# Two-layer graph attention with residual norms on one core: the last graph's second attention by halves of destinations, its normalization and store by quarters of rows

**Trace summary.** How to read it: one execution, slowest core, us unless ns; L and a number is a source line. 1 busy time by engine, 2 the same in 40 slices (tenths; PEclk the granted TensorE clock), 3 DMA queues, 4 the chain that set the end, 5 groups by cost and what they waited for, 6 DMA issues and landing times.

```text
span 949.0 us, 17110 instructions
## 1 busy us (share of the span) xinstructions
PE 885.2 (93%) x5873; PEld 746.4 (79%) x5873; DVE 783.5 (83%) x2170; ACT 741.6 (78%) x1474; POOL 470.4 (50%) x445
## 2 busy tenths in 40 slices
PE   1688989999999999999999999999999999989974
PEld 1456878897978888897888889797888889778863
DVE  4568977998889889888989989888989988788852
ACT  2457978797979889797987889797987879778751
POOL 2016463574656545454745555464654545554611
PEclk9989989999999999999999999999999999999997
DMA  8121001010111111110111111011111000000010
GB/s 248 45 80 55 24 1 45 23 46 3 47 42 45 45 46 46 46 45 2 45 45 46 45 45 46 4 48 41 45 45 45 2 23 2 22 24 1 2 44 23
DMA packets 28677, 37.40 MB, mean 39 GB/s; under 512 B 944, under 2 KB 20016, under 8 KB 28592
## 3 DMA queue, kind: packets, MB, share of 16 engines
q1 hardware_dynamic: 28592, 36.31, 12.0%
HBM read 27.92 MB, written 8.39 MB: 38 GB/s over the span
## 4 chain that ended last, share of the span: by engine, by line
PE 87%; ACT 5%; DVE 3%; DMA 2%; issue 1%; POOL 1%; SPq 0%; ACTq 0%; POOLq 0%; DVEq 0%
PE bank L405 22%; PE bank L309 12%; PE bank L430 12%; PE bank L441 12%; PE bank L350 11%; PE bank L323 6%; PE bank L264 5%; PE bank L417 3%; PE bank L253 1%; PE bank L292 1%; PE bank L334 1%; DVE logit L1576 1%; ACT attn L1051 1%; ACT logit L1100 1%; DMA adj_t<-in_adj_dram 1%
## 5 line engine op out<-in xcount | busy, mean ns | idle before, releaser
L834 POOL TENSOR_TENSOR logit<-logit,mask 128x1024 f32<-128x1024 f32 x160 | 347.7, 2185 | 126.2 <-ACT logit L1100 126.2
L1100 ACT ACTIVATE logit<-bank,xl 128x512 f32<-128x512 f32 x320 | 201.2, 704 | 85.4 <-PE bank L264 85.4
L405 PEld LDWEIGHTS bank<-xl,logit 128*128 128x128 f32 x2048 | 243.9, 192 | 10.8 <-issue 6.2
L405 PE MATMUL bank<-xl,logit 128*128 128x129 f32 x2048 | 250.6, 276 | 0.1
L1564 DVE CUSTOM_DVE_ANT_0 junk<-bank,mask_T 128x512 bf16<-128x512 f32 x320 | 201.7, 686 | 22.1 <-PE bank L264 22.1
L1576 DVE TENSOR_TENSOR logit<-logit,bank 128x1024 f32<-128x1024 f32 x160 | 191.0, 1208 | 6.7 <-PE bank L253 4.4
L350 PE MATMUL bank<-w_t,x1T 128*128 128x258 f32 (+1 forms) x512 | 137.7, 395 | 3.7 <-ACT x1T L1090 3.7
L441 PE MATMUL bank<-xl,logit 128*128 128x257 f32 x512 | 124.0, 387 | 3.6 <-ACT logit L1143 3.6
L309 PE MATMUL bank<-attn,xs 128*128 128x512 f32 x256 | 120.9, 616 | 6.7 <-ACT xs L1060 6.7
L430 PE MATMUL bank<-w_t,hid_T 128*128 128x259 f32 x512 | 124.4, 386 | 0.8 <-ACT hid_T L1170 0.8
L441 PEld LDWEIGHTS bank<-xl,logit 128*128 128x128 f32 x512 | 93.9, 193 | 15.4 <-ACT logit L1143 4.0
(11 more groups left out here) (113 smaller groups left out, 1256.8 us busy)
## 6 DMA issues: line engine op xcount, KB each, us to landing
adj_t<-in_adj_dram SPq DMA_DIRECT2D x16, 1024.0 KB, 5.2
x_t<-in_x_dram SPq DMA_DIRECT2D x16, 512.0 KB, 4.2
out_dram<-out_t SPq DMA_DIRECT2D x16, 512.0 KB, 5.0
w_t<-in_L_gnn_W_dram SPq DMA_DIRECT2D x3, 256.0 KB, 6.3
w_t<-in_L_gnn_W_dram SPq DMA_DIRECT2D x1, 512.0 KB, 5.9
hid_T<-in_L_gnn_a_dram SPq DMA_DIRECT2D x1, 256.0 KB, 5.5
hid_T<-in_L_gnn_att_src_dram SPq DMA_DIRECT2D x1, 256.0 KB, 6.4
hid_T<-in_L_gnn_att_dst_dram SPq DMA_DIRECT2D x1, 256.0 KB, 6.5
```

The source lines that it names most:

```text
L405: last = nc.tensor.matmul(u.bank[:, j * D1:(j + 1) * D1], logit[n][:, k, q * P:(q + 1) * P], xl1[g % 2][:, k, n * D1:(n + 1) * D1], start= ...
L834: nc.gpsimd.tensor_tensor(logit[n][:, b, :], logit[n][:, b, :], mask[g % 4][:, b, :], ALU.add).then_inc(masked_ready[layer], 1)
L1100: last = nc.scalar.activation(logit[n][:, b, :], u.bank[:], ACT.Prelu, bias=a_col(g, n, b), alpha=SLOPE)
```

**Starting point.**

- time, median of 3: 951.34 us (950.70 to 952.26)
- profiled execution, its own time: 950.77 us
- its span in the trace: 949.0 us
- TensorE / weight loads / VectorE / ScalarE / GpSimd busy: 93% / 79% / 83% / 78% / 50%
- mean granted TensorE clock: 0.98
- span from the last projection's bank row (921.0 us) to the end: 28.0 us

**Reference program.**

```python
def gat_layer(x, mask, W, a_src, a_dst, bias, concat):
    B, N, _ = x.shape
    H, F = a_src.shape
    xl = (x @ W).reshape(B, N, H, F)
    asrc = jnp.einsum('bnhf,hf->bnh', xl, a_src)
    adst = jnp.einsum('bnhf,hf->bnh', xl, a_dst)
    e = jax.nn.leaky_relu(asrc[:, :, None, :] + adst[:, None, :, :], NEG_SLOPE)
    e = jnp.where(mask[..., None], e, NEG_INF)
    attn = jax.nn.softmax(e, axis=1)
    out = jnp.einsum('bsdh,bshf->bdhf', attn, xl)
    ...
mask = (adj > 0) | jnp.eye(N, dtype=bool)[None]
h = jax.nn.elu(gat_layer(x, mask, W1, att_src1, att_dst1, b1, concat=True))
h = gat_layer(h, mask, W2, att_src2, att_dst2, b2, concat=False)
...
x = _layernorm(x + _L0_gnn_ref(x, L0_gnn_W, L0_gnn_a, adj), axis=-1)
x = _layernorm(x + _L1_gnn_ref(adj, x, L1_gnn_W1, ...), axis=-1)
```

**Change tried.** For the last graph only, each engine's calls at the end of its closing are replaced by a function `finish`. The leaky logits, the mask, the subtraction and the exponential go by halves of the 512 destinations, each over all four source blocks; the upper bounds' leaky relu is two pieces of one column per half, which read the maxima with the destination scores as bias (the separate GpSimd addition is gone), and its broadcast over a bank is made in two halves, in two banks. The first two blocks of the product wait for the first half, the last two for the second. Behind the product, VectorE takes each block of 128 rows through reciprocal, residual sum, statistics and variance, GpSimd takes the power for that block, VectorE (before: ScalarE) scales it, with the scaling of one block placed after the variance of the next, and each block of 128 rows is stored by itself, 128 KB. The other 15 graphs are untouched.

```diff
@@ (names)
+        last_shift = shift[LAST_BATCH][:, 0, 0, :]
+        half_top = sem("half_top")
@@ (TensorE)
+            def finish(g):
+                for j in range(2):
+                    u = take("c_row", g, LAST, j)
+                    pe.wait_ge(shift_ready[1], nth(1, g, 0) + j)
+                    for b in (2 * j, 2 * j + 1):
+                        last = nc.tensor.transpose(u.bank[:, b * P:(b + 1) * P],
+                                                   last_shift[:, b:b + 1].broadcast_to([P, P]), ident[:])
+                    last.then_inc(u.full, 1)
+                for q in range(NB):
+                    u = take("product2", g, q)
+                    if q % 2 == 0:
+                        pe.wait_ge(exp_ready[1], whole(g, LAST) + q // 2)
+                    for k in range(NB):
+                        last = nc.tensor.matmul(u.bank[:, 0:F + 1], logit[LAST][:, k, q * P:(q + 1) * P],
+                                                xl2[:, k, 0:F1], start=(k == 0), stop=(k == NB - 1))
+                    last.then_inc(u.full, 1)
@@ (TensorE, closing)
-                c_row(15, LAST)
-                product2(15, 0)
...
-                product2(15, 3)
             opening()
             for t in range(FIRST, LAST_STEP):
                 step(t)
             closing()
+            finish(G - 1)
@@ (SyncE)
-                store(t - 6)
-            sp.wait_ge(out_stored, 16 * G)
+                if t - 6 < G - 1:
+                    store(t - 6)
+            for q in range(NB):
+                sp.wait_ge(out_ready, nth(1, G - 1, q))
+                sp.dma_start(out[G - 1, q * P:(q + 1) * P, :], out_t[:, q, :]).then_inc(out_stored, 16)
+            sp.wait_ge(out_stored, 16 * (G - 1 + NB))
@@ (GpSimd)
+            def finish(g):
+                for j in range(2):
+                    d = slice(2 * P * j, 2 * P * (j + 1))
+                    if j == 0:
+                        pool.wait_ge(leaky_ready[1], whole(g, LAST))
+                    else:
+                        ring.emptied(pool, "b_row", g, LAST)
+                    nc.gpsimd.tensor_tensor(logit[LAST][:, :, d], logit[LAST][:, :, d], mask[g % 4][:, :, d],
+                                            ALU.add).then_inc(masked_ready[1], 1)
+                for q in range(NB):
+                    pool.wait_ge(var2_ready, nth(1, g, q))
+                    nc.gpsimd.tensor_tensor(rstd2[:, q:q + 1], var_eps2[:, q:q + 1], minus_half[:, q:q + 1],
+                                            ALU.pow).then_inc(rstd2_ready, 1)
@@ (GpSimd, closing)
-                masked(15, LAST, 0)
-                joints(15, LAST_BATCH)
-                masked(15, LAST, 1)
-                rstd_2(15)
@@ (ScalarE)
+            def finish(g):
+                u = ring.full_for(act, "b_row", g, LAST)
+                ring.filled_too(act, ("product2", g - 1, NB - 1), "b_row", g, LAST)
+                for j in range(2):
+                    d = slice(2 * P * j, 2 * P * (j + 1))
+                    for b in range(NB):
+                        last = nc.scalar.activation(logit[LAST][:, b, d], u.bank[:, d], ACT.Prelu,
+                                                    bias=a_col(g, LAST, b), alpha=SLOPE)
+                    last.then_inc(leaky_ready[1] if j == 0 else u.free, 1)
+                    if j == 0:
+                        act.wait_ge(half_top, 1)
+                    else:
+                        ring.emptied(act, "a_row", g, LAST)
+                    for b in (2 * j, 2 * j + 1):
+                        last = nc.scalar.activation(last_shift[:, b:b + 1], top[:, LAST, b:b + 1], ACT.Prelu,
+                                                    bias=xl2[:, b, F1 + 1:F1 + 2], alpha=SLOPE)
+                    last.then_inc(shift_ready[1], 1)
+                for j in range(2):
+                    d = slice(2 * P * j, 2 * P * (j + 1))
+                    ring.emptied(act, "c_row", g, LAST, j)
+                    nc.scalar.activation(logit[LAST][:, :, d], logit[LAST][:, :, d],
+                                         ACT.Exp).then_inc(exp_ready[1], 1)
@@ (ScalarE, closing)
-                leaky(15, LAST, 0)
-                leaky(15, LAST, 1)
-                shifts(15, LAST_BATCH)
-                expo(15, LAST, 0)
-                expo(15, LAST, 1)
-                normed2(15)
@@ (VectorE)
+            def finish(g):
+                u = ring.full_for(dve, "a_row", g, LAST)
+                ring.emptied(dve, "a_row", *junk_user.pop())
+                for b in range(NB):
+                    last = nc.vector.tensor_tensor_reduce(junk[:, b, :], u.bank[:], mask_T[g % 4][:, b, :], 1.0, LOWEST,
+                                                          ALU.add, ALU.max, top[:, LAST, b:b + 1])
+                    if b == 1:
+                        last.then_inc(half_top, 1)
+                last.then_inc(u.free, 1)
+                for j in range(2):
+                    d = slice(2 * P * j, 2 * P * (j + 1))
+                    dve.wait_ge(masked_ready[1], nth(2, g, j))
+                    u = ring.full_for(dve, "c_row", g, LAST, j)
+                    row = u.bank[:, d].rearrange("p (a n) -> p a n", a=1).broadcast_to([P, NB, 2 * P])
+                    nc.vector.tensor_tensor(logit[LAST][:, :, d], logit[LAST][:, :, d], row,
+                                            ALU.subtract).then_inc(u.free, 1)
+                dve.wait_ge(out_ready, nth(1, g - 1, 0))
+                dve.wait_ge(out_stored, 16 * g)
+                for q in range(NB + 1):
+                    if q < NB:
+                        u = ring.full_for(dve, "product2", g, q)
+                        nc.vector.reciprocal(rden2[:, q:q + 1], u.bank[:, F:F + 1]).then_inc(rden2_ready, 1)
+                        dve.wait_ge(rden2_ready, nth(NB, g, q))
+                        nc.vector.scalar_tensor_tensor(out=y2[:, q, :], in0=u.bank[:, 0:F], scalar=rden2[:, q:q + 1],
+                                                       in1=x1[g % 3][:, q, :], op0=ALU.mult,
+                                                       op1=ALU.add).then_inc(u.free, 1)
+                        ring.emptied(dve, "product2", g, q)
+                        nc.vector.bn_stats(stats2[:, q, :], y2[:, q, :]).then_inc(stats2_ready, 1)
+                        dve.wait_ge(stats2_ready, nth(1, g, q))
+                        nc.vector.bn_aggr(moments2[:, q, :], stats2[:, q, :]).then_inc(moments2_ready, 1)
+                        dve.wait_ge(moments2_ready, nth(1, g, q))
+                        nc.vector.tensor_scalar(var_eps2[:, q:q + 1], moments2[:, q, 1:2], EPS, None,
+                                                ALU.add).then_inc(var2_ready, 1)
+                    if q > 0:
+                        dve.wait_ge(rstd2_ready, nth(2, g, q - 1))
+                        nc.vector.tensor_scalar(out_t[:, q - 1, :], y2[:, q - 1, :], moments2[:, q - 1, 0:1],
+                                                rstd2[:, q - 1:q], ALU.subtract, ALU.mult).then_inc(out_ready, 1)
@@ (VectorE, closing)
-                maxima(15, LAST)
-                shifted(15, LAST, 0)
-                shifted(15, LAST, 1)
-                denominators2(15, 0)
...
-                summed2(15, 3)
-                spreads2(15)
```

More of the change, by code:

```diff
@@ L729, in closing @@
                 a_row(15, LAST)
-                c_row(15, LAST)
-                product2(15, 0)
-                product2(15, 1)
-                product2(15, 2)
-                product2(15, 3)
             opening()
```

**Outcome.** New time over old: 0.9924, so faster.

| | before | after |
|---|---|---|
| time, median of 6 | 951.19 us (950.70 to 952.26) | 944.18 us (942.17 to 945.50) |
| ratio, 95% interval | | 0.9924 (0.9912 to 0.9935) |
| profiled execution: time, span | 950.77, 949.0 us | 945.50, 943.7 us |
| row of the last destination scores to the end of the span | 28.03 us | 20.42 us |

A forecast was written before the change was run, and what follows sets the result against it. The prediction took the chain of waits from engine to engine after the last graph's projections as the bound. Savings of 2.2 + 3.2 + 0.9 = 6.3 us of 949.0 us went with a forecast of 945.2 us, range 943.6 to 947.8 us.

The forecast's parts named there:

- Nothing overlaps at the end, so what is saved there comes out of the time almost whole: After the last graph's projections: waits chain from engine to engine without overlap, so savings leave the time almost whole.
- The product starts 2.2 us earlier: Last graph's logits: split by destinations, the product's first block needs one half, starting at 927.8 instead of 930.04 us.
- The second half is ready before the third block wants it, and the first block is slow again: Last graph's product: second half ready near 930 us, before the third block; first block again 3.8 us at clock 0.50.
- The product itself takes as long as before: Last graph's product: starting 2.2 us earlier, its last block ends at 937.0 us instead of 939.2.
- the sum: Savings at the last graph's end: 2.2 + 3.2 + 0.9 = 6.3 us of 949.0 us.
- 3.3 us behind the product instead of 6.5: Last graph's normalization: only the last quarter remains behind the product, ending at 940.3 us; 3.2 us saved.
- A store of 128 KB ends 0.9 us sooner than one of 512 KB: Last output store: 128 KB estimated at 2.4 us, to 942.7 us, against 3.3 us for 512 KB.
- The strongest way to no gain: Last product: clock stays 0.50, about 14 us instead of 9.1; fixed costs eat the rest; about 951.5 us; slower 0.03.

**Why the prediction was right.**

The prediction gave 945.2 us with a range of 943.6 to 947.8 us; the time was 944.18 us. The main cause of the gain is overlap at the end of the program, from the last graph's row of destination scores on: the second half of the last graph's logits now runs beside the product, and so does the normalization of its first three row blocks. This stretch went from 28.03 to 20.42 us. With the first overlap alone taken away again it was 2.6 us longer, with the second alone 5.0 us longer. What the claims came to, one by one:

- **Nothing overlaps at the end, so what is saved there comes out of the time almost whole.** Right in the second part; "nothing" was too strong. In the 9.07 us ahead of the product before the change VectorE, ScalarE and GpSimd were busy for 4.88, 4.74 and 4.36 us, which is more than 9.07 in all, and 1.71 us of VectorE's work ran beside the product. But the product waited for all of the logits, and the statistics waited for all of the product. The stretch lost 7.6 us and the median 7.0 us. With the logits changed alone the stretch lost 2.8 us, with normalization and store changed alone 4.8 us; the two add up to the whole.
- **The product starts 2.2 us earlier.** It started 2.38 us earlier. When its first block was made to wait for both halves again, it started 2.08 us later than with the whole change. Overlap is therefore 2.08 us of the gain; dropping the GpSimd addition, together with the other order of the pieces, is 0.30 us. The leaky pieces of half width were taken at 0.4 us each; four took 1.57 us, 0.39 us each. The Trainium skill, page "ScalarE: Activation LUTs", section "What ACT_TABLE_LOAD costs", gives 280 ns + 0.833 ns per column for an activation with a bias operand, of which neighbours overlap 93 ns. An estimate from that page is 493 ns for one of 256 columns and 400 ns from one start to the next; in the trace one takes 453 to 483 ns, so the page is a little high here.
- **The second half is ready before the third block wants it, and the first block is slow again.** Both right. The second half was ready at 931.92 us, when the first block (929.98 to 933.62 us) was still under way, and the granted clock was 0.50 for the first 3.1 us of it.
- **The product itself takes as long as before.** This term was mis-sized: 8.71 us instead of 9.13, so 0.4 us more was saved than the sum had. The granted clock was back at 1.00 after 3.1 us of the product instead of 3.9. The 0.8 us between these do twice the work at 1.00, which is an estimated 0.4 us saved.
- **3.3 us behind the product instead of 6.5.** It was 2.86 us, the largest miss of the sum (3.65 us saved instead of 3.2). The backlog of VectorE was 0.14 us where 0.3 was taken, the part from the reciprocal to the variance 1.54 us where 1.7 was taken, the power of one column 0.65 us where 0.9 was taken; the scaling took 0.41 us. That the gain here needs the overlap was shown by letting the normalization start only behind the whole product: the same quartered work then ended 7.96 us behind it, 5.1 us later than with overlap and 1.4 us later than the old tail's 6.54 us. The old tail had 1.7 us of VectorE's work beside the product itself. So the new overlap hides about 3.4 us more than the old one (5.1 less 1.7), which is nearly all of the 3.65 us saved; this split is an estimate.
- **A store of 128 KB ends 0.9 us sooner than one of 512 KB.** It was 2.15 instead of 3.29 us, 1.1 us. With one store of 512 KB put back behind the quarters it was 3.36 us. The prediction shows no working for the 2.4 us that it took for the small store. The Trainium skill, page "DMA: Bandwidth & Descriptors", section "Anatomy of one DMA — SWDGE (gpsimd) path", gives about 2.0 us plus the bytes at 436 GB/s for a transfer on GpSimd's path; an estimate from it is 0.9 us between the two sizes. These stores are issued from SyncE, and the runs show 1.2 us; the measurement decides.
- **The strongest way to no gain: TensorE's clock stays low through the product and fixed costs eat the rest.** It did not happen. The last three blocks had a clock of 1.00. The quarters did give VectorE 0.8 us more work (5.1 against 4.3 us, without the scaling that moved to it), but the normalization of three of the four blocks was hidden beside the product. The prediction took 14 us for a product wholly at the low clock; that is too little, since one of its four blocks took 3.8 us at that clock before, which makes 15.2 us.

The sum was 6.3 us, the stretch gave 7.6 us, and 7.0 us arrived in the median. The mechanism was right and every term of the sum came out larger than it was taken, by 0.2 to 0.45 us. That 944.18 us lies only 1.0 us from the forecast is in part luck: 0.6 us of the stretch did not arrive. The prediction also does not say how it goes from 6.3 us to 945.2 us; the time before less 6.3 us is 945.0 us.

What the stretch does not explain lies in front of it. Median time less stretch is 923.2 us for the kernel before and 922.1 to 923.8 us for the new one and the five part changes: 923.8 with the whole change, 923.6 with the logits alone, 922.3 with the tail alone, 922.1 with both halves waited for, 922.6 without the overlapped normalization, 923.8 with one store. This takes each kernel's stretch from one trace, and the kernel with one store ran on a chip on which the kernel before took 1.0 us longer than on that of the other part changes (952.09 against 951.06 us). These values don't follow what was changed, and one kernel's executions alone spread over 3.3 us. The traces place the scatter: they reach the row at 920.2 to 923.3 us, and all but 0.5 us of that difference is there before 60 us, in code that the change does not touch. Whether the 0.6 us were lost there by chance is not shown, since the executions at the median have no trace.

**What to carry to other kernels.**

At the end of a program, where one item goes through the engines alone, cut each stage along the axis that the next stage consumes (here: destinations, not sources), so that its first piece can start the next engine. Judge the cut by what it hides, not by what it costs: the quartered normalization gives VectorE 0.8 us more work and takes 3.7 us off the end. Compare the pace of the engine that is fed with that of the one that feeds it: here VectorE takes 1.79 us a block and TensorE 1.69 us, so they are nearly level, and finer pieces promise little. That last step is an expectation; no run tried other cuts. Let the last store be a small one, which was worth 1.2 us.

**What the runs showed that was not expected.**

A shorter idle time ahead of the product went with a shorter product, and TensorE's clock shows how. In the four kernels in which the product began after 1.59 us without matrix work, its first block had a mean granted clock of 0.57 or 0.58, and the product took 8.60 to 8.71 us. In the three in which it began after 3.60 to 3.67 us without matrix work, the first block had 0.50 throughout and the product took 9.13 to 9.29 us. In both groups the product started at 0.50 (1.2 GHz). In the new kernel the clock went to 1.00 (2.4 GHz) 3.1 us into it (0.50 up to 933.0 us, a mean of 0.85 to 933.3 us, 1.00 from there), in the kernel before 3.9 us into it (0.50 up to 933.88 us, 0.65 to 934.0 us, 1.00 from there). Shortening the wait ahead of the product by 2 us thus went with another 0.4 to 0.7 us inside it. No run changed the idle time alone, so this is what seven kernels have in common and not a test.

A power on GpSimd for one column (0.65 us, 0.56 us for the first) costs nearly two thirds of one for four columns (1.02 us), so four of them cost more than twice the single one; but in quarters only the last one is on the chain.
